# Both bounds in one element-wise operation on GpSimd, for all five magnitude tensors of an fp8 quantization

## What was changed

The floor `max(v, 1.5 * 2^14)` becomes `max(min(v, 2^40), 1.5 * 2^14)` in one instruction with two operations. A magnitude here is at most 448 * 2^20, below 2^29, so the bound 2^40 changes no value. The floor of chunk 2 goes from VectorE's list to GpSimd's, between "out.0" and "add.2".

```diff
+MOST_RAISED = 2.0 ** 40
@@ DVE_STEPS
-    xscale.2 scale.3 ffn.0 s.7.2.1 s.7.2.0 raise.2 qinv.3 s.6.2.0 s.6.2.1 max.3 high.3 low.3 xscale.3 s.7.0.0 s.7.0.1
+    xscale.2 scale.3 ffn.0 s.7.2.1 s.7.2.0 qinv.3 s.6.2.0 s.6.2.1 max.3 high.3 low.3 xscale.3 s.7.0.0 s.7.0.1
@@ POOL_STEPS
-    add.0 round.0 raise.1 xc.3 deq.0 add.1 round.1 vq.2 deq.1 vq.3 out.0 add.2 round.2 deq.2 raise.3 add.3 round.3
+    add.0 round.0 raise.1 xc.3 deq.0 add.1 round.1 vq.2 deq.1 vq.3 out.0 raise.2 add.2 round.2 deq.2 raise.3 add.3 round.3
@@ raise_magnitude
             eng.wait_ge(abs_ready, abs_at[c] + 1)
             big = work_of(raised, c)
-            tensor_scalar(big, big, LEAST_RAISED, None, ALU.max).then_inc(raised_ready[c], 1)
+            tensor_scalar(big, big, MOST_RAISED, LEAST_RAISED, ALU.min, ALU.max).then_inc(raised_ready[c], 1)
```

## The program it belongs to

```python
def _quant_dequant(x_flat):                      # blocks of 128, fp8 e4m3
    xb = x_flat.reshape(-1, BLOCK)
    s = jnp.max(jnp.abs(xb), axis=1, keepdims=True) / MAXVAL      # 448
    q = (xb / s).astype(jnp.float8_e4m3fn)
    return (q.astype(jnp.float32) * s).reshape(x_flat.shape)

def _L0_ffn_ref(x, weight):
    out = _quant_dequant(x) @ _quant_dequant(weight).T
...
xn = _layernorm(x, axis=-1)                      # x: 2 x 1024 x 256, fp32
x = x + _L0_attn_ref(xn, Wq, Wkv_down, Wk_up, Wv_up) + _L0_ffn_ref(xn, L0_ffn_weight)
```

## Where the time went without the edit

| | |
|---|---|
| time, median of 3 runs | 64.89 us (64.73 to 64.97) |
| profiled execution: span of the slowest core on the page | 62.7 us (cores 62.0 to 63.1) |
| granted TensorE clock, mean by core | 0.984 to 1.000 |
| PE busy | 55.0 us, 88% |
| VectorE busy | 48.0 us, 77% |
| GpSimd busy | 40.3 us, 64% |
| ScalarE busy | 39.0 us, 62% |
| floor of 128x512 on GpSimd (L411), one | 1.49 us |
| floor of 128x128 on GpSimd (L411), one | 0.53 us |
| floor of 128x512 on VectorE (L411), one | 0.42 us |

### Its profile

One profiled execution on the slowest core, in us unless ns is written; L12 is line 12 of the kernel. 1 busy time (PEld: TensorE's weight loads), 2 busy tenths in 40 slices (PEclk: granted clock), 3 DMA queues, 4 the chain that ended last, 5 costly groups with the idle time before them and its releaser, 6 DMA issues.

```text
span 62.7 us, 1903 instructions; the slowest of 8 cores (62.0 to 63.1 us)
## 1 busy us (share of the span) xinstructions
PE 55.0 (88%) x683; PEld 35.0 (56%) x683; DVE 48.0 (77%) x156; ACT 39.0 (62%) x68; POOL 40.3 (64%) x83
## 2 busy tenths in 40 slices
PE   2998999947999999989899996999699999999900
PEld 0334899927774666545425353843154677767900
DVE  3018999999999999998699999799976973305340
ACT  2922671155768927767878249999529977993000
POOL 4794506245699994999999704909996099970020
PEclk9999999999999999999999999999999999999999
DMA  0598700000000000000000000000100000000111
GB/s 0 103 370 184 242 10 0 0 0 5 0 0 0 10 0 5 0 0 10 0 0 0 0 10 0 0 5 0 42 10 0 0 0 10 0 0 0 42 42 42
DMA packets 2264, 1.79 MB, mean 29 GB/s; under 512 B 1232, under 2 KB 1872, under 8 KB 2256
## 3 DMA queue, kind: packets, MB, share of 16 engines
q1 hardware_dynamic: 2112, 1.49, 9.6%
q10 hardware_dynamic: 144, 0.20, 0.9%
HBM read 1.43 MB, written 0.26 MB: 27 GB/s over the span
## 4 chain that ended last, share of the span: by engine, by line
PE 57%; DVE 23%; DMA 6%; ACT 5%; issue 3%; POOLq 1%; DVEq 0%
PE ps L1056 13%; PE ps L900 8%; PE ps L983 7%; PE ps L1035 6%; DMA xs<-x 6%; PE ps L1090 5%; DVE stats L713 4%; DVE block_max L794 4%; ACT probs L657 4%; PE ps L1080 4%; PE ps L952 3%; PE ps L970 3%; PE ps L936 2%; PE ps L998 2%; DVE split L813 2%
## 5 line engine op out<-in xcount | busy, mean ns | idle before, releaser
L794 DVE TENSOR_REDUCE block_max<-ps 128x2 f32<-128x512 f32 (+1 forms) x40 | 23.6, 631 | 2.2 <-PE ps L983 1.9
L657 ACT ACTIVATE probs<-ps,exp_scale 128x1024 f32<-128x1024 f32 (+1 forms) x20 | 19.6, 1027 | 3.5 <-PE ps L1035 3.5
L1056 PE MATMUL ps<-probs,v_sb 128*17 128x128 f32 (+1 forms) x216 | 11.3, 312 | 0.0
L536 POOL TENSOR_TENSOR scaled<-xc,qinv 128x256 f32<-128x256 f32 x8 | 4.7, 612 | 5.2 <-DVE qinv L854 5.2
L900 PE MATMUL ps<-zeros_bf 128*128 128x256 bf16 x41 | 7.1, 276 | 0.8 <-ACT probs L657 0.8
L983 PE MATMUL ps<-qk 48*128 48x256 f16 (+1 forms) x80 | 7.4, 259 | 0.2
L1035 PE MATMUL ps<-qk 50*128 50x128 f16 (+1 forms) x108 | 7.3, 235 | 0.2
L523 POOL TENSOR_TENSOR xc<-xs,moments 128x256 f32<-128x256 f32 x8 | 4.7, 614 | 3.0 <-DVE moments L717 3.0
L411 POOL TENSOR_SCALAR raised<-raised 128x512 f32<-128x512 f32 (+1 forms) x4 | 4.9, 1246 | 2.2 <-ACT raised L643 2.2
L553 POOL TENSOR_TENSOR quantized<-summed,raised 128x256 f32<-128x256 f32 (+1 forms) x9 | 6.1, 697 | 0.4
L886 PE MATMUL ps<-zeros_bf 128*128 128x512 bf16 x13 | 5.2, 549 | 1.2 <-DVE zeros_bf L670 1.2
(11 more groups left out here) (121 smaller groups left out, 106.8 us busy)
## 6 DMA issues: line engine op xcount, KB each, us to landing
xs<-x SPq DMA_DIRECT2D x3, 256.0 KB, 5.3
xs<-x SPq DMA_DIRECT2D x2, 128.0 KB, 3.6
weights<-wqkv ACTq DMA_DIRECT2D x1, 192.0 KB, 3.9
out<-out_sb SPq DMA_DIRECT2D x3, 64.0 KB, 1.7
table_sb<-table SPq DMA_DIRECT2D x1, 112.0 KB, 5.3
w_sb<-wffn SPq DMA_DIRECT2D x1, 64.0 KB, 5.0
out<-out_sb SPq DMA_DIRECT2D x2, 32.0 KB, 1.5
```

Source lines behind the costliest of these rows:

```text
L657: nc.scalar.activation(probs[:, k % PR, :, 0:w].rearrange("p (g b) n -> p b g n", b=PAIR_HEADS), ps[:, low:high + 1:high - low, 0:PAIR_HEA ...
L794: nc.vector.tensor_reduce(block_max[:, i, bank_heads(b), u], words(e, PAIR_HEADS * n * P).rearrange("p (h n) -> p h n", h=PAIR_HEADS), axi ...
L1056: ins = nc.tensor.matmul(ps[32 * h:32 * h + VC, O_BANK, at:at + n * P], v_sb[:, j + m, h, :], probs[:, k % PR, h, m * n * P:(m + 1) * n * ...
```

## Expected

TensorE was taken to bound the kernel where the change acts, with two waits in the second half. Savings of 0.6 + 0.3 = 0.9 us, some 0.2 coming back, gave 0.7 us less: 64.2 us, range 63.5 to 65.3.

## On the chip

New time over old: 1.0137, so slower.

| | before | after |
|---|---|---|
| time, median of 4 runs each, same chip | 64.93 us (64.73 to 65.12) | 65.90 us (65.51 to 66.52) |
| ratio after / before, 95% interval | | 1.0137 (1.009 to 1.0183) |
| spans of the eight cores | 62.0 to 63.1 us | 62.1 to 63.9 us |
| one floor of 128x512 on GpSimd | 1.49 us | 0.61 us |
| GpSimd busy | 40.3 us | 38.1 us |

The kernel became slower by about 1.4%. The page of the profile after is that of core 4; the page before was that of core 7 (62.7 us), while the longest span before was 63.1 us, on core 4.

What follows compares the result with a forecast made beforehand.

Steps and rivals of the forecast that it cites:

- The contention in stage 3: VectorE's row-maxima splits ahead of stage 3's shift: 0.94 us is contention with GpSimd's two-input additions; TensorE's 0.6 us wait goes.
- The length of the floor: GpSimd's floor with two operations: estimated at 0.9 us, against 1.48 us with one; called the uncertain term.
- The sum: TensorE's waits in the second half: 0.6 + 0.3 = 0.9 us saved, some 0.2 back as other waits, 0.7 less.
- The last chain: GpSimd's final floor, add, subtract, dequantize: floor ends 0.6 us earlier, removing 0.3 of TensorE's 0.4 us wait.
- The rival of a doubled floor: GpSimd's floor about 3 us, chunk 2's and last dequantizations late, TensorE waits 1.5 us or more: about 66.2 us; slower 0.21.
- this case: Pair as long as max alone on GpSimd: chunk 2's dequantization ends a microsecond later, half is lost, 64.5 us.
- The end: Behind the last dequantization: the prediction counted no term there; its last one was the 0.3 us ahead of it.

Runs made afterwards that it cites:

- the kernel before with the longer stream: The kernel before with each 256-column product with zeros issued as two of 128 columns, nothing else; 65.13 us, ratio to the kernel before 0.9983.

## Review

### Why the prediction was wrong

The change was forecast to take 0.7 us off (64.2 us, with 63.5 to 65.3 as the range) and the kernel took 65.90 us in place of 64.93, ratio 1.0137 (1.009 to 1.0183).

The main cause of the slowdown is a wait behind the computation. On three of eight cores a 16 KB fetch of TensorE's instructions began at 60.4 to 60.6 us, just ahead of the last output stores; it took 0.9 to 1.6 us, and these cores ended 3.4 to 3.7 us after their last addition in place of 2.2. The computation itself, from the first turn of queries and keys on TensorE to the last output addition, was only 0.11 us longer (46.15 against 46.04). With TensorE's products with zeros issued as twice as many of half the width, which moved that fetch to 56.3 to 57.7 us and left the computation at 46.15 us, the changed kernel took as long as the kernel before: ratio 1.0004 (0.9978 to 1.003). The kernel before, with the same split of the products, took 0.9983 of its time. So all of the loss but about 0.2% goes with where that fetch falls. The forecast of 0.7 us less missed this end, and it missed the computation too, which was to become shorter. Why the change moves the fetch stays open: TensorE's instructions are the same, and only their times shift by up to 0.8 us. The fetch starts also differ from core to core within one run.

Step by step:

- **The contention in stage 3: right.** The prediction read 0.94 us of VectorE's two splits as a wait for GpSimd's two-input additions, and said that with the one-input floor there instead TensorE would no longer wait 0.6 us. The splits fell from 0.77 and 0.65 us to 0.33 and 0.18, and the stage gave 0.72 us. With the pair alone, and the floor of that chunk still on VectorE, the splits stayed at 0.78 and 0.65 us and the stage gave nothing.
- **The length of the floor: right in direction, mis-sized.** Estimated at 0.9 us, it takes 0.61 in place of 1.49.
- **The sum left out what ran beside the other floors: this step failed.** It took the same mechanism into account in stage 3 only. Two slow floors at 20 to 22 us had been shielding VectorE's stage-0 splits and a `unit_scale`, 0.17 and 0.16 us long. Once they were short, GpSimd's two-input operations came forward into that stretch and the same instructions took 0.48 and 0.50 us: 0.5 us lost. In stage 2 another 0.3 was lost: a `unit_scale` took 0.68 us in place of 0.30, and TensorE's next scores waited 0.25 us for VectorE. The sum had 0.2 us coming back as other waits; 0.8 us came back before stage 3 and 0.1 behind it. With all floors slow, chunk 2's moved to GpSimd as well, both early losses were gone. With the first two floors made slow again, and the rest of the change and the split products kept, the kernel took 64.62 us, 0.55 less, and was faster than the kernel before by 1% (0.9902, 0.9868 to 0.9935).
- **The last chain: this step failed too, by a misread wait.** 0.3 us were counted for a shorter floor ahead of the last dequantization, out of a 0.4 us wait of TensorE. That wait is for the dequantization of chunk 1, at 41 us, and it stayed at 0.4; ahead of the last chunk TensorE's loads showed no wait before. From the last shift to the last addition it went from 9.33 to 9.25 us: 0.08.
- **The rival of a doubled floor: wrong cause.** The kernel did get slower, but with a shorter floor. With the move and max alone GpSimd's chain did come late, and TensorE's loads waited 1.0 us for the dequantization of chunk 2. That took back the 0.72 us of stage 3, and no more: the computation took 46.0 us. The kernel took 65.67 us, 1.0049 of the time before (1.0006 to 1.0091), and that excess is not in the computation of its trace. The prediction had put this case at 64.5 us, with half of the gain kept.
- **The end: this step failed, and it is the larger part of the loss.** The prediction stopped at the last dequantization and took the 2.2 us behind the last addition as fixed. Of the 0.97 us lost, 0.11 is computation, and the rest lies behind it.

The Trainium skill, "SBUF — State Buffer", section "Who interferes with whom", says that VectorE and GpSimd share a pair of ports which the first to start holds for its whole instruction, and that a VectorE instruction with two inputs in SBUF contends with a GpSimd instruction that reads SBUF. Against GpSimd's two-input operations the traces agree: 0.17 us became 0.48, and 0.18 became 0.65, and the VectorE instruction ended 0.02 to 0.05 us after the GpSimd one. Against GpSimd's one-input floor they mostly do not: a split with two inputs in SBUF took 0.18 us inside a stretch of floors of 1.98 us, as it does with GpSimd idle. Here the measurement decides.

### What to carry to other kernels

When a side engine gets faster, list what every other engine ran beside the old, slow instruction, at all its places, before counting the gain of one. When a wait is to be saved, find by its time which instruction it stands ahead of: the line alone is shared by all chunks. A slow instruction that rarely interferes can be a shield; here slowing two of five floors down again won 0.55 us. And when the end of a kernel moves by more than its computation, look at the last transfers: an instruction fetch among them cost 0.9 to 1.6 us on the cores that it hit, and splitting 41 filler products in two moved it.

### What the runs showed of the hardware

- On GpSimd the pair min, max is faster than max alone: 0.29 against 0.53 us for 128 elements a partition, 0.61 against 1.49 for 512. Between the two sizes that is 0.83 ns an element (0.32 us over 384) against 2.5 (0.96 over 384). The Trainium skill, "GPSIMD Engine Reference", section "Engine selection", has one-input operations at roughly line rate. VectorE took 0.42 us for the same floor of 128x512, so the pair agrees better with that than max alone does.
- One 16 KB instruction fetch is a single packet of 0.9 to 1.9 us. With one just ahead, the last two stores landed after 2.3 to 3.1 us (the median of the two) in place of 1.5; on two of the three cores the issue of the last store took 1.84 and 1.96 us in place of 0.43, on the third it stayed at 0.43.
- A split or `unit_scale` of 128x4 or 128x8 that VectorE began with over 0.2 us of a GpSimd two-input operation left ended 0.02 to 0.05 us after that operation: they took 0.31, 0.54, 0.65 and 0.68 us where 0.26, 0.49, 0.61 and 0.66 us of it were left. A split that began 0.01 us before the addition (44.80 against 44.81 us in the changed kernel) took 0.18 us.
- Beside the one-input floor most of them took 0.16 to 0.18 us, and the 128x4 split 0.21 to 0.33. The floor is no sure shield: on one core of the kernel before with the longer stream, `unit_scale` took 0.67 us and ended 0.03 us after the floor, and that core's attention came 0.19 us later than the others'.
